# Opening and ending of an attention kernel on eight cores: an earlier identity matrix, another order of the first products, FFN sums by TensorE, last stores on two queues

## The chip, the cores and the metric

The kernel runs on all 8 cores of one Trainium2 chip. Each core computes its own share of the batches (2 of 16) and the cores exchange nothing. The metric is the device time of one execution in microseconds (us), that of the slowest core.

## What is computed

A block of three steps on tokens of width 128, in sequences of 512, all in float32:

```python
x = x + 0.5 * ffn(layernorm(x))      # 8 experts, top 2 of them by softmax(x @ Wr)
x = x + attention(layernorm(x))      # 16 heads of 64, rotary on half of a head, causal
x = x + 0.5 * ffn(layernorm(x))

# ffn, for each token, over its two chosen experts e:  sum of p[e] * (x @ Wi[e]) @ Wo[e]
```

The experts have no nonlinearity in between, so the kernel multiplies the two factors of an expert once, M[e] = Wi[e] @ Wo[e], and then gives every token the product with all eight M[e], weighed by a gate that is 0 for the six that were not chosen.

## The kernel before, in words

One core holds two sequences, batches 0 and 1, of 512 tokens each: 4 tiles (t = 0 to 3) of 128 tokens. The order of the work is written out by hand for each engine, and semaphores tie the engines together. There are three stretches:

- **The opening** (functions named `prologue`): the first norm and FFN of batch 0 with nothing else to overlap it, then the norm before attention and the first projections.
- **The body**: 16 head pairs (8 for each batch), with the FFNs of the other batch spread over them by a table. The change does not touch it.
- **The ending** (`epilogue`): the last attention pair, the last norm and FFN of batch 1, the last two tiles (2 and 3) of the second FFN of batch 0, and the stores.

An FFN needs these steps. VectorE (DVE in the profile) takes the statistics of the tiles and subtracts the mean (`norm_stats`, `norm_apply`); the factor with the standard deviation is multiplied in later. TensorE (PE) transposes the four tiles (`turn`, L406), which needs the identity matrix `ident`. DVE copies the transposed tokens to `xT_full` (L925). PE multiplies them with the router weights `Wr` (`logits`, L416); ScalarE (ACT) copies the logits, and DVE ranks the experts and makes the gates (`rank_experts` from L940 and `gates` to L997), with one exponential by ACT (`route_exp`) in between. The expert products are done with each operand split into a high and a low part, in three matmuls (`split_product`, L386 to L388). For that ACT rounds to the high part (`high`, and `m_higher` for the products M) and DVE subtracts to get the low one (`low`, `m_lower`). Half c = 0 of an `edge` FFN is experts 0 to 3, half c = 1 is experts 4 to 7, and each (tile, half) fills one PSUM bank of 128x512.

The first FFN of batch 0 and the last of batch 1 are the two that stand open, with no attention beside them. In the code they are `edge` 0 and 1. There the eight weighed experts of a tile are summed in two ways: DVE adds the first four to the token tile one after the other (`edge_mix`, L1032, 16 instructions for the four tiles), and ACT scales the other four into an SBUF buffer `Z_edge` (`edge_gate`, L712, 16 instructions), where GpSimd (POOL) adds them up (`edge_sum`, L1305 to L1310), and DVE adds the result to the token tile (L1044, L1047).

In the ending, ACT also scales the 16 parts of batch 0's tiles 2 and 3 (`tail_gate`, L731), and POOL adds these up (`add_up`, L1284 to L1294); the products come from `tail_experts` on PE.

Two kinds of instruction on PE do no work of the problem: `keep_warm` (L393) issues matmuls on zeros, in numbers set by the constants `WARM_...`. They keep TensorE active where it would wait.

Loads go out on two queues, that of SyncE (SP) and that of ACT, in program order. The two halves of the first tokens are first on each. The factors Wi and Wo come in two groups of four experts (`factors_in`); the product of a group is `products(g)` (L592). SP waits for the tokens before it issues the second group.

Of the kernel before, what the change touches and what calls it, by code (L numbers as in the profile page):

```python
# [8 lines left out]
ALU = mybir.AluOpType  # L9
# [3 lines left out]
P = 128  # L13
# [10 lines left out]
QT = S // P  # L24
# [12 lines left out]
WARM_START = 16  # L37
WARM_FULL = 3
WARM_NORM = 31
# [4 lines left out]
WARM_FIRST = 3  # L44
WARM_LAST = 5
WARM_TAIL = 6
# [144 lines left out]
def build(nc, x, w_qkv, w_o, w_r, w_i, w_out, cos_q, sin_q, cos_k, sin_k, ident_d, rank_d, mask_d, out):  # L191
    outer = ExitStack()
    with outer:
# [23 lines left out]
        with ExitStack() as st:  # L217
# [3 lines left out]
            def asem(name):  # L221
# [70 lines left out]
            SHORT = 2  # L292
            Z_edge = Z[:, :, :, :].rearrange("p a e d -> p (a e) d").rearrange("p (t e) d -> p t e d", e=HALF)
# [9 lines left out]
            edge_ready, edge_mixed, edge_read_dve, edge_read_act, edge_added, edge_half_sum, edge_third, edge_done = (  # L303
                asem(n) for n in ("edge_ready", "edge_mixed", "edge_read_dve", "edge_read_act", "edge_added",
                                  "edge_half_sum", "edge_third", "edge_done"))
# [25 lines left out]
            def edge_order(edge):  # L331

                return [(t, c) for c in range(2) for t in range(QT)] if edge == 0 else [(t, c) for t in range(QT) for c in range(2)]

            def edge_count(edge, t, c):
                return edge * QT * 2 + edge_order(edge).index((t, c)) + 1

# [34 lines left out]
            with nc.Block() as block:  # L372

                @block.tensor
                def _(pe):
# [43 lines left out]
                    def edge_experts(w, b, edge, halves=(0, 1)):  # L419

                        for t, c in edge_order(edge):
# [6 lines left out]
                            tok, cols = slice(t * P, (t + 1) * P), slice(c * BANK, (c + 1) * BANK)  # L428
                            split_product(banks[:, EDGE_BANK[u % len(EDGE_BANK)], :], xT_hi[w][:, tok], xT_lo[w][:, tok],
                                          M_hi[:, cols], M_lo[:, cols]).then_inc(edge_ready, 1)  # L430
# [165 lines left out]
                    def prologue():  # L596
# [3 lines left out]
                        products(0)  # L600
# [8 lines left out]
                        both_parts("1", 0, 0)  # L609

# [869 lines left out]
```

## Time and profile before

| | us |
|---|---|
| median of 3 runs | 257.07 |
| lowest and highest of them | 255.99, 257.65 |
| the profiled execution, its own time | 256.27 |
| its span on the slowest core (core 7) | 254.5 |
| spans of the other cores | 252.7 to 253.7 |

The span goes from the first instruction to the last; the execution's own time has 1.8 us more around it. The page gives PE 236.0 us busy (93% of the span), DVE 186.4 (73%), ACT 158.5 (62%) and POOL 125.2 (49%). A row of the timeline is: start in us from the span's start, time taken in us, engine, line, operation, output <- inputs, shapes, and how many were merged; in brackets the idle time before it and what ended that. Matmul records of a float32 product come in two per matmul, those of a transpose in one.

### The profile page before, as it was taken

The numbers are of one execution on the slowest core, as the hardware profiler recorded it, in microseconds if no ns is written. First come the engines' busy times: TensorE is split into PE (matmuls) and PEld (weight loads), VectorE is DVE, ScalarE is ACT, GpSimd is POOL, SyncE is SP. The second block draws the span as 40 slices with busy tenths as digits, with TensorE's granted clock in tenths as the row PEclk, the third lists the DMA queues.
The fourth block names the chain that finished last, engine by engine and source line by source line (L and its number), as shares of the span: only waits on it lengthen the run. The fifth ranks groups of instructions, "written<-read, shape, count | busy, mean of one in ns | idle before, by whom it ended". The sixth has DMA issues, their size and how long they took to land.

```text
span 254.5 us, 4465 instructions; the slowest of 8 cores (252.7 to 254.5 us)
## 1 busy us (share of the span) xinstructions
PE 236.0 (93%) x1418; PEld 157.8 (62%) x1418; DVE 186.4 (73%) x629; ACT 158.5 (62%) x488; POOL 125.2 (49%) x124
## 2 busy tenths in 40 slices
PE   7899987799989999989999999999999999999980
PEld 6688755466555757555766675565758556667760
DVE  3497688776997886987766649778585995753596
ACT  2257238377748365677668676778766679682733
POOL 3035449594649767856280807263543340404854
PEclk9999999999999999999999999999999999999996
DMA  6990000000000000000000000000000000000011
GB/s 99 318 331 24 0 0 1 0 3 1 0 4 0 0 3 1 1 3 0 0 3 0 1 3 1 0 3 0 0 4 0 0 3 1 1 3 0 0 41 41
DMA packets 4326, 5.69 MB, mean 22 GB/s; under 512 B 592, under 2 KB 2896, under 8 KB 4176
## 3 DMA queue, kind: packets, MB, share of 16 engines
q1 hardware_dynamic: 3744, 5.22, 7.2%
q10 hardware_dynamic: 560, 0.20, 0.3%
q8 instruction: 11, 0.18, 0.3%
q14 instruction: 11, 0.09, 0.1%
HBM read 4.89 MB, written 0.52 MB: 21 GB/s over the span
## 4 chain that ended last, share of the span: by engine, by line
PE 78%; DVE 8%; ACT 6%; POOL 3%; DMA 2%; issue 2%; SPq 0%; DVEq 0%; POOLq 0%; ACTq 0%
PE banks L498 16%; PE banks L512 14%; PE banks L532 13%; PE banks L565 6%; PE banks L393 5%; PE banks L474 4%; PE banks L386 4%; PE banks L387 3%; PE banks L388 3%; ACT probs L752 3%; PE banks L478 3%; PE banks L475 3%; DMA probsT<-in_L_ffn_Wo_dram 2%; PE banks L545 2%; ACT probsT L764 2%
## 5 line engine op out<-in xcount | busy, mean ns | idle before, releaser
L752 ACT ACTIVATE probs<-probs,negmax 128x512 f32<-128x512 f32 (+3 forms) x128 | 70.6, 556 | 24.3 <-DVE negmax L1097 24.3
L1097 DVE CUSTOM_DVE_ANT_0 probs<-banks,causal 128x512 f32<-128x512 f32 (+3 forms) x128 | 56.0, 485 | 31.0 <-PE banks L498 30.8
L764 ACT ACTIVATE probsT<-banks 128x512 f32<-128x512 f32 (+3 forms) x128 | 48.6, 435 | 31.3 <-PE banks L512 31.0
L1264 POOL TENSOR_TENSOR rot<-rot,tables 128x512 f32<-128x512 f32 x30 | 38.8, 1293 | 59.4 <-DVE rot L1057 58.2
L512 PEld LDWEIGHTS banks<-ident,probs 128*128 128x128 f32 x320 | 34.9, 141 | 29.5 <-ACT probs L752 14.1
L498 PE MATMUL banks<-rot 64*128 64x512 f32 (+3 forms) x256 | 47.2, 468 | 1.7 <-ACT probsT L764 1.7
L512 PE MATMUL banks<-ident,probs 128*128 128x128 f32 x320 | 46.5, 280 | 0.0
L1270 POOL TENSOR_TENSOR rot<-rot 128x512 f32<-128x512 f32 x30 | 38.4, 1281 | 2.4
L532 PE MATMUL banks<-probsT,V 128*64 128x128 f32 (+3 forms) x256 | 38.2, 439 | 0.4 <-ACT probsT L764 0.4
L498 PEld LDWEIGHTS banks<-rot 64*128 64x128 f32 x256 | 20.8, 185 | 18.4 <-ACT probsT L764 8.7
L752 ACT ACTIVATION_READ_ACCUMULATOR probs<-probs,negmax 128x1 f32 x128 | 24.6, 192 | 0.0
L532 PEld LDWEIGHTS banks<-probsT,V 128*64 128x64 f32 x256 | 15.9, 136 | 13.7 <-issue 10.1
L393 PE MATMUL banks<-zeros 128*128 128x512 f32 x82 | 22.5, 420 | 1.3 <-POOL zeros L1340 1.3
L1284 POOL TENSOR_TENSOR Z<-Z 128x512 f32<-128x512 f32 x8 | 10.5, 1318 | 25.8 <-DVE Z L1013 25.6
L1057 DVE STREAM_SHUFFLE rot<-banks 128x512 f32<-128x512 f32 x30 | 22.1, 736 | 0.0
L1056 DVE TENSOR_TENSOR rot<-banks,tables 128x512 f32<-128x512 f32 x30 | 20.6, 686 | 0.5 <-PE banks L478 0.5
L393 PEld LDWEIGHTS banks<-zeros 128*128 128x128 f32 x82 | 16.2, 203 | 4.8 <-POOL zeros L1340 1.3
L474 PE MATMUL banks<-xT_hi,W_hi 128*128 128x512 f32 x32 | 15.2, 475 | 0.9 <-issue 0.9
L565 PE MATMUL banks<-WoT,OT 128*128 128x128 f32 x128 | 15.7, 276 | 0.0
L565 PEld LDWEIGHTS banks<-WoT,OT 128*128 128x128 f32 x128 | 15.1, 192 | 1.0 <-issue 0.8
L386 PE MATMUL banks<-M_hi,xT_hi 128*128 128x512 f32 x32 | 13.7, 428 | 0.4 <-DVE xT_lo L932 0.4
L1335 POOL TENSOR_TENSOR W_lo<-wn,W_hi 128x512 fp32r<-128x512 f32 x6 | 7.7, 1288 | 10.6 <-DVE gate L997 8.9
(103 smaller groups left out, 340.6 us busy)
## 6 DMA issues: line engine op xcount, KB each, us to landing
wn<-in_L_attn_W_qkv_dram SPq DMA_DIRECT2D x1, 1024.0 KB, 7.9
probsT<-in_L_ffn_Wi_dram SPq DMA_DIRECT2D x2, 256.0 KB, 5.1
probsT<-in_L_ffn_Wo_dram SPq DMA_DIRECT2D x2, 256.0 KB, 5.6
wn<-in_L_attn_W_qkv_dram SPq DMA_DIRECT2D x1, 512.0 KB, 10.4
WoT<-in_L_attn_W_o_dram SPq DMA_DIRECT2D x1, 512.0 KB, 11.0
tables<-in_cos_q_dram SPq DMA_DIRECT2D x1, 256.0 KB, 8.2
tables<-in_sin_q_dram SPq DMA_DIRECT2D x1, 256.0 KB, 8.6
tables<-in_cos_k_dram SPq DMA_DIRECT2D x1, 256.0 KB, 8.7
```

The lines of the kernel that those rows point to most:

```text
L386: pe.matmul(o, l_hi, r_hi, start=True, stop=False)
L393: pe.matmul(o, zeros[:, 0:P], zeros[:, :], start=True, stop=True)
L474: pe.matmul(o, W_hi[:, w, cols], xT_hi[""][:, :], start=True, stop=False)
L498: mm = pe.matmul(unit_bank(pair, u, a)[:, at:at + n], rot[OWN[a], r, 0, q], rot[OWN[a], r, 2, 0:n], start=(i == UNITS[u][0]), stop=(i == U ...
L512: mm = pe.transpose(unit_bank(pair, u, a)[:, to:to + P], probs[:, a, at:at + P], ident[:, :])
L532: mm = pe.matmul(banks[a * DK:(a + 1) * DK, O_BANK, j * P:S], V[:, j, hd * DK:(hd + 1) * DK], probsT[:, a, j, j * P:S], start=(j == QT - 1 ...
L565: mm = pe.matmul(o[:, i * P:(i + 1) * P], OT[:, p, i * P:(i + 1) * P], WoT[:, p, :], start=(p == pairs[0] and (i == 0 or last and i == QT ...
L752: ex = act.activation(probs[:, a, cols], probs[:, a, cols], ACT.Exp, scale=-1.0, bias=negmax[:, a, i:i + 1], accum_out=den[:, p % 2, i, a: ...
L764: cp = act.activation(probsT[:, a, 0:i + 1, i * P:(i + 1) * P], of.rearrange("p (j c) -> p j c", c=P), ACT.Copy)
L1097: mx = dve.tensor_tensor_reduce(probs[:, a, cols], unit_bank(pair, u, a)[:, at:at + (i + 1) * P], causal[:, S - (i + 1) * P:S], -1.0, 3e38 ...
L1264: pool.tensor_tensor(rot[:, r, n + 1, :], rot[:, r, n + 1, :], tables[:, n + 1, :], ALU.mult).then_inc(sin_done, 1)
L1270: pool.tensor_tensor(rot[:, r, n, :], rot[:, r, n, :], rot[:, r, n + 1, :], ALU.add).then_inc(qk_sum, 1)
```

## The change

It has these parts.

1. **Loads.** `ident` moves from second place on the ACT queue to second on the SP queue; `Wr` is now second on ACT. `rank_table` moves from SP to third on ACT. SP no longer waits for the tokens before the second group of factors.
2. **Order on PE in the opening.** 12 filler matmuls instead of 16 come first; the transposes and the logits come ahead of both factor products. 2 fillers stand before and 5 between the factor products, and the 3 behind them are gone.
3. **Experts in tile pairs.** Both open FFNs go through (t0, c0), (t1, c0), (t0, c1), (t1, c1) and then the same for tiles 2 and 3. In the opening the halves were outermost, in the ending the tiles. The third matmul of a split product waits for the low part of the tokens by itself, so that the first two need only the high part.
4. **Sums by TensorE.** `Z_edge` now lies in the idle half of `probsT`. PE adds its parts by multiplying each with `ident` and accumulating in PSUM (`edge_sum`): 4 matmuls of 128x128 for a tile, 2 for tile 0, whose parts POOL adds in pairs first (`edge_pairs`, one instruction). DVE adds two tiles at once from PSUM (`edge_add`, 128x256). The fillers after the opening's FFN fall from 31 to 13.
5. **The ending.** The 6 fillers before the last transposes are gone and those before the logits fall from 5 to 4. ACT scales tile 2 of batch 0 before the last high part and the logits, and tile 3 behind them. POOL adds tile 3 up behind `edge_pairs`. PE waits for the scaled tiles bank by bank and not for both before the last experts.
6. **Stores.** Tiles 0 to 2 of batch 0 go out on SP when tile 2 is done; tile 3 goes out on the ACT queue at ACT's end.

```diff
-WARM_START = 16
+WARM_START = 12
-WARM_NORM = 31
+WARM_NORM = 13
-WARM_FIRST = 3
-WARM_LAST = 5
-WARM_TAIL = 6
+WARM_FACTORS = (2, 5)
+WARM_LAST = 4
+WARM_TAIL = 0
...
-                return [(t, c) for c in range(2) for t in range(QT)] if edge == 0 else [(t, c) for t in range(QT) for c in range(2)]
+                return [(t0 + n, c) for t0 in range(0, QT, 2) for c in range(2) for n in range(2)]
...
-                    def split_product(o, l_hi, l_lo, r_hi, r_lo):
+                    def split_product(o, l_hi, l_lo, r_hi, r_lo, low_parts=lambda: None):
                         pe.matmul(o, l_hi, r_hi, start=True, stop=False)
                         pe.matmul(o, l_hi, r_lo, start=False, stop=False)
+                        low_parts()
                         return pe.matmul(o, l_lo, r_hi, start=False, stop=True)
...
+                            if edge and EDGE_BANK[u] in TAIL_EXPERT_BANK:
+                                pe.wait_ge(tail_gated, TAIL_EXPERT_BANK.index(EDGE_BANK[u]) // 2 + 1)
...
+                    def edge_sum(edge, t0):
+                        for n in range(2):
+                            left = HALF // 2 if t0 + n < PAIRED else HALF
+                            if t0 + n < PAIRED:
+                                pe.wait_ge(edge_paired, edge * PAIRED + t0 + n + 1)
+                            for e in range(left):
+                                if t0 + n >= PAIRED:
+                                    pe.wait_ge(edge_read_act, edge_gated(edge, t0 + n, e if n else HALF - 1))
+                                mm = pe.matmul(edge_sums(t0)[:, n, :], ident[:, :], Z_edge[:, t0 + n, e],
+                                               start=(e == 0), stop=(e == left - 1), skip_group_check=True)
+                        mm.then_inc(edge_half_sum, 1)
...
-                        products(0)
                         pe.wait_ge(ident_in, 16)
                         turn("1", 0, 0)
                         pe.wait_ge(wr_in, 16)
                         logits("1", 0, 0, WARM_FULL)
+                        keep_warm(banks[:, EDGE_BANK[0], :], WARM_FACTORS[0])
+                        products(0)
+                        keep_warm(banks[:, EDGE_BANK[0], :], WARM_FACTORS[1])
                         products(1)
-                        keep_warm(banks[:, EDGE_BANK[0], :], WARM_FIRST)
...
+                        edge_sum(0, 0)
+                        edge_sum(0, 2)
                         keep_warm(banks[:, EDGE_BANK[0], :], WARM_NORM)
...
-                        tail_gate("2", B - 2)
+                        tail_gate("2", B - 2, 0)
                         run(EPILOGUE, B - 1)
+                        tail_gate("2", B - 2, 1)
                         route_exp("2", B - 1, 0)
...
+                    def edge_add(b, edge, t0):
+                        dve.wait_ge(edge_read_dve, edge * QT + t0 + 2)
+                        dve.wait_ge(edge_half_sum, edge * 2 + t0 // 2 + 1)
+                        x_two = X[:, b * QT + t0:b * QT + t0 + 2, :]
+                        dve.tensor_tensor(x_two, edge_sums(t0), x_two, ALU.add).then_inc(edge_done, 1)
...
                     sp.dma_start(X[:, 0:QT // 2, :], tokens[:, 0:QT // 2, :]).then_inc(x_first_in, 16)
+                    sp.dma_start(ident[:, :], ident_d).then_inc(ident_in, 16)
...
-                    sp.wait_ge(x_first_in, 32)
```

The first place is the head of PE's program. `probsT` in it holds the factors, `xn` the normed tokens, `zeros` the fillers' operand. Before:

```order
L393 MATMUL banks<-zeros 128x512 x15
L592 MATMUL banks<-probsT 128x128 [waits factors_a_in]
L592 MATMUL banks<-probsT 128x128 x3
L406 MATMUL banks<-ident,xn 128x128 [waits xn_done,ident_in]
L406 MATMUL banks<-ident,xn 128x128 [waits xn_done] x3
L393 MATMUL banks<-zeros 128x512 [waits wr_in]
L393 MATMUL banks<-zeros 128x512 x2
L416 MATMUL banks<-Wr,xT_full 128x8 [waits full_done]
L416 MATMUL banks<-Wr,xT_full 128x8 x3
L592 MATMUL banks<-probsT 128x128 [waits factors_b_in]
L592 MATMUL banks<-probsT 128x128 x3
L393 MATMUL banks<-zeros 128x512 x3
```

The same place now, from the end of the first fillers to the first expert:

```order
L402 MATMUL banks<-zeros 128x512 x11
L415 MATMUL banks<-ident,xn 128x128 [waits xn_done,ident_in]
L415 MATMUL banks<-ident,xn 128x128 [waits xn_done] x3
L402 MATMUL banks<-zeros 128x512 [waits wr_in]
L402 MATMUL banks<-zeros 128x512 x2
L425 MATMUL banks<-Wr,xT_full 128x8 [waits full_done]
L425 MATMUL banks<-Wr,xT_full 128x8 x3
L402 MATMUL banks<-zeros 128x512 x2
L622 MATMUL banks<-probsT 128x128 [waits factors_a_in]
L622 MATMUL banks<-probsT 128x128 x3
L402 MATMUL banks<-zeros 128x512 x5
L622 MATMUL banks<-probsT 128x128 [waits factors_b_in]
```

The transposes and the logits no longer stand behind the wait for the first factors; both products now stand behind the logits.

The second place is the end of ACT's program, from the last copy of R to the last FFN. Rows that write `Z` scale batch 0's tiles 2 and 3, rows of 128x32 are the logits and the exponential. Before:

```order
L774 ACTIVATE R<-banks 128x512
L731 ACTIVATE Z<-banks,gate 128x128 x16
L690 ACTIVATE xT_hi<-xT_full 128x512
L696 ACTIVATE logit<-banks 128x32
L701 ACTIVATE expo<-shifted 128x32
L712 ACTIVATE Z<-banks,gate 128x128 x16
```

The same place now:

```order
L801 ACTIVATE R<-banks 128x512
L758 ACTIVATE Z<-banks,gate 128x128 x8
L718 ACTIVATE xT_hi<-xT_full 128x512
L724 ACTIVATE logit<-banks 128x32
L758 ACTIVATE Z<-banks,gate 128x128 x8
L729 ACTIVATE expo<-shifted 128x32
L740 ACTIVATE probsT<-banks,gate 128x128 x16
L882 DMA out_dram<-X 128x128
```

The second eight of these scalings now stand behind the high part and the logits.

## Rows read from the trace of the kernel before

**Rows 1.** Chain of waits, opening, core 7: start us, us, what
```profile
1.72 6.24 DMA probsT<-in_L_ffn_Wo_dram
```

**Rows 2.** Timeline of PE, opening, core 7
```profile
1.34 5.51 PE L393 MATMUL banks<-zeros 128*128 128x512 f32 x16 [1.34 <-POOL zeros L1340]
8.01 1.16 PE L592 MATMUL banks<-probsT 128*128 128x128 f32 x8 [1.15 <-DMA probsT<-in_L_ffn_Wo_dram]
9.00 0.60 PE L406 MATMUL banks<-ident,xn 128*128 128x128 f32 x4
...
10.38 1.06 PE L416 MATMUL banks<-Wr,xT_full 128*128 128x8 f32 x8
...
12.97 0.39 PE L386 MATMUL banks<-M_hi,xT_hi 128*128 128x512 f32 x1
...
18.56 7.20 PE L393 MATMUL banks<-zeros 128*128 128x512 f32 x31
25.82 1.01 PE L406 MATMUL banks<-ident,xn 128*128 128x128 f32 x4
```

**Rows 3.** Timeline of DVE, opening, core 7
```profile
5.28 0.87 DVE L912 TENSOR_SCALAR xn<-X,meanvar 128x128 f32<-128x128 f32 x4
9.64 0.69 DVE L925 COPY xT_full<-banks 128x512 f32<-128x512 f32 x1 [3.49 <-PE banks L406]
...
11.78 0.19 DVE L940 TENSOR_REDUCE top<-logit 128x4 f32<-128x32 f32 x1
...
13.81 0.68 DVE L1175 TENSOR_TENSOR M_lo<-banks,M_hi 128x512 fp32r<-128x512 f32 x1
...
15.24 0.19 DVE L997 TENSOR_TENSOR gate<-chosen,inv_scaled 128x32 f32<-128x32 f32 x1
...
23.28 0.29 DVE L867 BATCH_NORM_STATS2 stats<-X 128x6 f32<-128x128 f32 x1
```

**Rows 4.** Timeline of ACT, opening, core 7
```profile
9.20 0.60 ACT L720 ACTIVATE M_hi<-banks 128x512 fp32r<-128x512 f32 x1 [5.65 <-PE banks L592]
...
16.74 4.23 ACT L712 ACTIVATE Z<-banks,gate 128x128 f32<-128x128 f32 x16 [2.49 <-PE banks L388]
```

**Rows 5.** Timeline of PE on core 5, its first row
```profile
1.34 6.80 PE L393 MATMUL banks<-zeros 128*128 128x512 f32 x16 [1.34 <-POOL zeros L1340]
```

**Rows 6.** DMA issues, core 7: tensor, queue, count, KB, median us to landing
```profile
ident<-in_ident_dram ACTq DMA_DIRECT2D x1, 64.0 KB, 6.0
...
Wr<-in_L_ffn_Wr_dram ACTq DMA_DIRECT2D x1, 4.0 KB, 6.4
```

**Rows 7.** Timeline of PE, ending, core 7
```profile
232.06 2.05 PE L565 MATMUL banks<-WoT,OT 128*128 128x128 f32 x16
...
236.74 1.55 PE L393 MATMUL banks<-zeros 128*128 128x512 f32 x6
238.13 0.60 PE L406 MATMUL banks<-ident,xn 128*128 128x128 f32 x4
```

**Rows 8.** Timeline of ACT, ending, core 7
```profile
234.91 4.23 ACT L731 ACTIVATE Z<-banks,gate 128x128 f32<-128x128 f32 x16 [4.05 <-PE banks L388]
```

**Rows 9.** Timeline of DVE, ending, core 7
```profile
234.15 0.43 DVE L1144 TENSOR_TENSOR X<-banks,X 128x256 f32<-128x256 f32 x1
...
241.00 0.17 DVE L940 TENSOR_REDUCE top<-logit 128x4 f32<-128x32 f32 x1
...
245.55 0.19 DVE L997 TENSOR_TENSOR gate<-chosen,inv_scaled 128x32 f32<-128x32 f32 x1
...
251.91 0.29 DVE L1047 TENSOR_TENSOR X<-X,Z 128x128 f32<-128x128 f32 x1
```

**Rows 10.** View of line L943, core 7: ns min/median/max, first and last start
```profile
L943 DVE TENSOR_TENSOR ge<-logit x4: 416/417/1411, 11.9 to 241.1; 128x256 f32<-128x256 f32 x4
```

**Rows 11.** Timeline of POOL, ending, core 7
```profile
240.61 1.61 POOL L1284 TENSOR_TENSOR Z<-Z 128x512 f32<-128x512 f32 x1
```

**Rows 12.** Timeline of SP, ending, core 7
```profile
251.18 1.43 SPq L1429 DMA_DIRECT2D out_dram<-X  x2
```

**Rows 13.** Windows of core 0: busy (x) of PE, PEld, DVE, ACT, POOL; PEclk; DMA; GB/s
```profile
20.00:22.00 2.00, 2.00 (x9) 1.69 (x8) 1.64 (x5) 2.00 (x6) 1.67 (x3) 0.81 0.06 18
```

More of the change, by code:

```diff
@@ L721, in m_higher, with tail_gate @@
                                        ).then_inc(m_high, 1)
[L723 to L725 removed]
+                    def tail_gate(w, b, n):
+                        for t in TAIL_TILES[n:n + 1]:
                             for e in range(E):
@@ L886, in norm_stats @@
                         if early:
-                            st_ = tile_stats(b, QT - 1)
+                            for i in range(QT // 2, QT):
+                                st_ = tile_stats(b, i)
                         for i in range(0 if not early else QT, QT):
@@ L1182, in prologue @@
                         norm_apply("1", 0, 0)
-                        low("1", 0, 0, lambda: m_lower(0))
+                        low("1", 0, 0)
                         dve.wait_ge(rank_in, 16)
                         rank_experts("1", 0, 0)
-                        gates("1", 0, 0, lambda: m_lower(1))
+                        gates("1", 0, 0, lambda: m_lower(0))
+                        m_lower(1)
                         edge_mix("1", 0, 0)
@@ L1389, in epilogue @@
                         pool.wait_ge(xn_done, norms("T2", B - 1, 0) * QT)
-                        for t in TAIL_TILES:
-                            add_up("2", B - 2, 0, t)
-                        edge_sum(1)
+                        add_up("2", B - 2, 0, TAIL_TILES[0])
+                        edge_pairs(1)
+                        add_up("2", B - 2, 0, TAIL_TILES[1])
                     batches(prologue, body, epilogue)
@@ L1415, in _, with store @@
                     o = out.rearrange("b (t p) d -> p b t d", p=P)
-                    def store(b, sh):
-                        sp.wait_ge(summed, tiles("Y2", b, sh, QT - 1))
-                        sp.dma_start(o[:, bass.ds(b + sh, 1), :, :], X[:, bass.ds((b + sh) * QT, QT), :].rearrange(
-                            "p (a t) d -> p a t d", a=1)).then_inc(out_done, 16)
+                    def store(b):
+                        for tiles_ in (slice(0, TAIL_TILES[1]),):
+                            sp.wait_ge(summed, tiles("Y2", b, 0, TAIL_TILES[0]))
+                            sp.dma_start(o[:, b, tiles_, :], X[:, b * QT + tiles_.start:b * QT + tiles_.stop, :]
+                                         ).then_inc(out_done, 16)
                     for b in range(B - 1):
-                        store(b, 0)
+                        store(b)
                     for t in range(0, QT, 2):
-                        sp.wait_ge(edge_done, QT + t + 2)
+                        sp.wait_ge(edge_done, QT // 2 + t // 2 + 1)
                         sp.dma_start(o[:, B - 1, t:t + 2, :], X[:, (B - 1) * QT + t:(B - 1) * QT + t + 2, :]).then_inc(out_done, 16)
-                    sp.wait_ge(out_done, 16 * (B - 1 + QT // 2))
+                    sp.wait_ge(out_done, 16 * (2 * (B - 1) + QT // 2))
 def shape_tables():
```

83 lines of the change are left out of this document (37 added, 46 removed).

## The prediction

> **What bounds the kernel now.** I read the page's engine shares and slices first, then the chain of waits, then the timelines of the engines in the two stretches that the change touches. PE is busy for 93% of the span, so an average says that only PE work counts. But in the opening and the ending much of that is fillers, and one has to read which wait ends last.
>
> In the opening the chain goes through the landing of the second transfer of the first factors: issued at 1.72, landed at 7.96 [rows 1]. Only then can the first product run, at 8.01, and the transposes stand behind it on PE at 9.00, though their input was ready at 6.15 (5.28 + 0.87) [rows 2, 3]. All that follows, the token copy at 9.64, the logits at 10.38, the ranking at 11.78, hangs from that. The gates are done at 15.43, ACT scales from 16.74, PE's last expert ends when the fillers begin at 18.56, and the last statistics end at 23.57 [rows 2 to 4]. So the opening is bound by a load that the transposes do not need.
>
> In the ending the chain goes from PE's 6 fillers at 236.74 to the transposes at 238.13, by the ranking on DVE from 241.00 to the gate at 245.74, and then by scaling and sums to the last addition, which ends at 252.20 [rows 7, 9]. PE's experts are done before ACT needs them. Behind that is the last of the two stores of SP [rows 12]: 2.3 us to the span's end at 254.5.
>
> **The opening, part by part.** I work out core 7 on its own clock first.
> Fillers: 16 took 5.51 us there and 6.80 on core 5 [rows 2, 5]. The chain's pitch at the high clock level (2.4 GHz) is 0.233 (31 fillers in 7.20). 6.80 / 16 is 0.425, the low level (1.2 GHz). So the level rose at about 5.3 us on core 7 and at 8.0 on core 5. With 12 fillers PE is free at 6.85 - 4 x 0.233 = 5.92 on core 7.
> Transposes: input ready at 6.15, `ident` needed by 5.5. It landed at 7.3 before (1.27 + 6.0), `Wr` at 8.2 [rows 6]. Now `ident` follows the tokens on SP (they land at 3.8), with 64 KB and nothing large ahead of it. No row shows this place; the bounds are 4.3 (half a microsecond behind the tokens) and 7.3 as before. I take 5, since the large transfers are issued behind it. `Wr` likewise: 4.5 to 8.2, I take 5.5. The transposes then end at 6.6 and the token copy runs 6.65 to 7.35, 3.0 us earlier.
> Logits at 7.4 (3 fillers lie beside the copy). From logits to ranking took 11.78 - 10.38 = 1.40, so the ranking begins at 8.8. From there to the gate's end took 3.65 with one M_lo in between; now M_lo of group 0 stands there instead of group 1: gate done at 12.45.
> The products are later than before: PE is done with the logits at 8.45, 2 fillers 0.47, product 1.0 to 9.9, 5 fillers 1.17, product 1.0 to 12.1, then M_hi 0.60 and M_lo 0.68 [rows 3, 4] to 13.45. The first two experts need only group 0: 12.1 to 13.5. The other six take 0.70 each (24 matmuls from 12.97 to 18.56), to 17.7, against 18.56 before.
> Sums on PE are new: 14 matmuls of 128x128. The nearest row is the output projection, 16 records of 8 matmuls in 2.05 [rows 7], in stream 0.1237 for a record, 0.2475 for a matmul: 3.5 us. The lower bound is the price of transposes, one record (0.12): 1.7. As each waits for a semaphore, the upper bound is 0.35 (one record's full 0.28 from that same row's shape, rounded up): 4.9. I take 0.2475, the row with the same shape and type; PE is done at 21.2. ACT has scaled the last part by 19.1 (4.23 for 16), so PE ends last here.
> One DVE addition 0.43 [rows 9] and two statistics 0.5: 22.15, against 23.57. That is 1.4 earlier. The 13 fillers (3.0) end at 24.2, as the new transposes get their input, so they cost nothing; they hide nothing either.
> With the clock's rise at 8 us, as on core 5, the 12 fillers end at 6.44, the transposes and fillers after them run at half pace, the logits start at about 8.7, and the 1.4 are gone. A rise at 7 leaves 0.8. The slowest core counts, so I take 0.8, with bounds 0 and 1.5.
>
> What else moves there costs nothing. W_hi and W_lo of the first piece now come behind ACT's scaling, at 19.1 and done by 21.0; they are needed for the projection at about 27, and ACT's other five pieces end by 22.4. The second factors are issued some 1 us earlier and needed 1 us later. `rank_table` is as small as `ident`, is issued behind `Wr` and is first asked for at 8.8; each us that it were later than that would be a us lost.
>
> **The skill's rule on the clock in that place.** On core 0 the granted clock from 20 to 22 us was 0.81 [rows 13], behind eight microseconds of dense experts, in the fillers; in the body it was 1.00. The Trainium skill, "TensorE: Matmul & The Clock Gate", section "Seeing it yourself", says that a peak-current limiter takes a die to 13/16 of the clock once three of its cores run dense matmuls, but not on all-zero operands. The number agrees with this row, the zeros do not, and neither does the body. If the rule held for the experts and sums, it would be rival F.
>
> **The ending.** On core 7's clock; times up to 236.8 stay.
> The 6 fillers before the transposes go; the tokens' last part was ready at 236.8 (235.92 + 0.87) and the transposes began at 238.13 [rows 7]. They now end at 237.35 and the copy at 238.05: 1.4 earlier. Logits 238.3 (4 fillers lie beside the copy), logits copied 239.5.
> ACT: the 16 scalings of 4.23 [rows 8] would have held the high part back until 239.14. In halves, the first eight end at 237.0, the high part follows at 238.1, and the second eight run from 239.5 to 241.6, behind the logits. The exponential can go at 241.6, and its operand is ready by then.
> DVE: the ranking begins at 239.6 and not at 241.0. Before, the way to the gate's end took 4.74 (241.00 to 245.74) [rows 9], against 3.65 in the opening with an M_lo in it that holds the next instruction back by 0.6: 3.05 without it, so 1.7 us of stall. Its comparison alone took 1.41 against 0.42 elsewhere [rows 10], while POOL added up tile 3 [rows 11]. Now POOL waits for `edge_pairs` in that time, since tile 3 stands behind it. Tile 2 still runs until 240.5 and may cost 0.4. From ranking to gate: 3.05 + 0.4, so the gate is done at 243.05, 2.7 earlier. The bounds are 1.4 (the stall stays) and 3.1 (no collision).
> PE experts: (t0, c0) at 239.3, two more to 241.4. The fourth waits for the second eight scalings, 241.65, and the eighth ends at 245.15. The added wait holds four experts behind it, but DVE needs those of tiles 2 and 3 only at 245.2 (ready at 243.75) and ACT at 245.2 (ready at 244.45).
> ACT scales from 243.1 to 247.3. PE sums tiles 0 and 1 (6 matmuls) to 246.65, tile 2 to 247.65, tile 3 to 248.65. One addition of 0.43 for the last two tiles: 249.15, against 252.20. That is 3.05 earlier, with bounds from 1.75 (stall stays) to 4.1 (sums at the price of transposes).
> Stores: the last one is issued on SP as before, with the same 2.3 behind it. POOL's tile 3 now runs from 245.0 to 248.2 (3.2 us, four additions) and its store goes out on ACT at 248.3: 0.9 ahead of the last one, so hidden; it would show if POOL were over 1 us later.
>
> The Trainium skill, "SBUF — State Buffer", section "Who interferes with whom", says that a DVE operation with two SBUF inputs and a GpSimd operation that reads SBUF block each other for the whole instruction. By it the new addition, one input of which is PSUM, is not blocked by tile 3, and the sum stays. No row before has this pair; blocked once, it would cost up to 0.5.
>
> **Sum.** 256.27 - 0.8 - 3.05 = 252.4 for the profiled execution, which lay 0.8 under the median of 257.07. So 253.2 for the median. A measurement of this kernel can tell about 1% from no change, that is 2.6 us: faster is under 254.5.
>
> **The ways it could go.**
> A, the forecast (0.52): 253.2, own range 252.2 to 254.0.
> B, the opening gives nothing (0.20): PE's first matmuls are at the low clock, or `Wr` is still late. For it: core 5 kept the low level to 8.0 [rows 5], and a load of 4 KB took 6.4 us [rows 6]. Against it: the small loads were behind the large ones then. 257.07 - 3.05 = 254.0.
> C, the stall on DVE stays in the ending (0.12): tile 2 is added up a little later than I think and falls on the ranking. The whole 1.7 of stall is 1.3 more than my 0.4: 254.5. For it, tile 2 ends only 0.9 behind the ranking's start; against it, the pair that collided is moved 4 us away.
> D, the sums are cheap (0.08): a matmul with the identity goes at the price of a transpose. Then PE is not last in the ending, 1.0 less there and about 0.5 in the opening: 251.7.
> E, slower: PE stays at the low level through the opening (0.04). The change puts a wait for `Wr` with nothing to do before it. Each us of PE work at the high level is then 1.83 (0.425 / 0.233). Experts, sums and products are 5.6 + 3.5 + 2.0 = 11.1 us, so up to 9.2 more: 253.2 + 9.2 = 262.4. It decides from 3.9 us lost on, that is once 4.7 us of such work go at the low level, until about 17 us. Against it: core 7 sat idle for 1.15 us before 8.01 and its products ran at the high pace all the same [rows 2].
> F, the clock at 0.81 in experts and sums of both stretches (0.04): 9.1 us of PE work in the opening grows by 2.1; in the ending by about 0.8. 256.1.
>
> Range: 251.5 to 255.3. It reaches from a little below D to B and C together (254.0 + 1.3 = 255.3), and leaves out E and F. Faster: A, D, most of B and half of C, 0.81; within 1%: the rest of these and F, 0.14; slower: E and mishaps like it, 0.05.
>
> **What would show it.** In the profile after: the token copy before 7.6 us on cores whose clock rose early (step 1 right); `ident` landing under 5.5; the gate of the opening near 12.5 and the last statistics near 22.2; sums at 0.25 a matmul; L943's fourth instance (now L976) under 0.8 us; the last gate 5.9 to 6.2 us before the last addition's end; the last addition near 249 on a core whose attention ends at 236.8. Wrong would be: PE idle before the logits, matmuls of 128x512 at 0.43 after 9 us, or POOL's tile 3 as the last thing before the last store.

## The result, and the profile after

The changed kernel takes 252.92 us (median of 4 runs, 252.76 to 254.11), against 257.06 for the kernel before: ratio 0.9867, interval 0.9843 to 0.9890. The same kernel once more, on another chip beside the last experiments, gave 252.99 against 257.00 (0.9831, 0.9805 to 0.9858). The profiled execution took 253.02, with spans of 249.2 to 251.2 us; the rows below are of core 0, the slowest.

The opening on PE, in the columns of [rows 2]:

```profile
1.34 5.49 PE L402 MATMUL banks<-zeros 128*128 128x512 f32 x12 [1.34 <-POOL zeros L1368]
6.63 1.04 PE L415 MATMUL banks<-ident,xn 128*128 128x128 f32 x4
...
8.46 1.06 PE L425 MATMUL banks<-Wr,xT_full 128*128 128x8 f32 x8
...
9.91 1.05 PE L622 MATMUL banks<-probsT 128*128 128x128 f32 x8
...
11.95 1.05 PE L622 MATMUL banks<-probsT 128*128 128x128 f32 x8
12.76 0.48 PE L394 MATMUL banks<-M_hi,xT_hi 128*128 128x512 f32 x1
...
18.72 3.29 PE L458 MATMUL banks<-probsT,ident 128*128 128x128 f32 x28
21.76 3.22 PE L402 MATMUL banks<-zeros 128*128 128x512 f32 x13
25.34 1.00 PE L415 MATMUL banks<-ident,xn 128*128 128x128 f32 x4 [0.36 <-DVE xn L951]
```

DVE in the same stretch:

```profile
7.71 0.69 DVE L958 COPY xT_full<-banks 128x512 f32<-128x512 f32 x1 [1.08 <-PE banks L415]
...
13.28 0.19 DVE L1030 TENSOR_TENSOR gate<-chosen,inv_scaled 128x32 f32<-128x32 f32 x1
13.67 0.69 DVE L1208 TENSOR_TENSOR M_lo<-banks,M_hi 128x512 fp32r<-128x512 f32 x1 [0.20 <-ACT M_hi L747]
...
22.11 0.42 DVE L1056 TENSOR_TENSOR X<-banks,X 128x256 f32<-128x256 f32 x1 [0.82 <-PE banks L458]
...
22.80 0.29 DVE L899 BATCH_NORM_STATS2 stats<-X 128x6 f32<-128x128 f32 x1
```

The transposes no longer wait for the factors of [rows 2] and run 2.4 us earlier, at 6.63. The gate, done at 15.43 before [rows 3], is done at 13.47. But the experts end at 18.72, where they ended at 18.56 on core 7 before, and the last statistics end at 23.09, where they ended at 23.57. PE's program is now the nearest bound of the opening: each matmul from 8.46 to 21.76 stands directly behind the one before it, but for a wait of 0.17 behind the second `M_lo`. How little lies behind that bound is shown by e6 below.

ACT in the same stretch, its second eight scalings, which answer to [rows 4]:

```profile
18.22 2.17 ACT L740 ACTIVATE probsT<-banks,gate 128x128 f32<-128x128 f32 x8 [0.56 <-PE banks L397]
```

They end at 20.39, 1.67 behind the experts. Before they ended at 20.97, 2.41 behind them.

The small loads, from the view of DMA issues (KB, us to landing):

```profile
ident<-in_ident_dram SPq DMA_DIRECT2D x1, 64.0 KB, 3.3
...
rank_table<-in_rank_dram ACTq DMA_DIRECT2D x1, 36.0 KB, 7.1
Wr<-in_L_ffn_Wr_dram ACTq DMA_DIRECT2D x1, 4.0 KB, 3.4
```

`ident` took 6.0 and `Wr` 6.4 in [rows 6]. `rank_table`, the third on its queue, landed at 8.9 (1.80 + 7.1), under a microsecond before the ranking at 9.85.

The ending on PE, DVE, ACT and POOL, which answer to [rows 7, 9], then [rows 8, 11]:

```profile
236.30 0.60 PE L415 MATMUL banks<-ident,xn 128*128 128x128 f32 x4
...
237.68 1.06 PE L425 MATMUL banks<-Wr,xT_full 128*128 128x8 f32 x8
...
245.06 3.39 PE L458 MATMUL banks<-probsT,ident 128*128 128x128 f32 x28
```
```profile
235.47 0.87 DVE L945 TENSOR_SCALAR xn<-X,meanvar 128x128 f32<-128x128 f32 x4
236.93 0.69 DVE L958 COPY xT_full<-banks 128x512 f32<-128x512 f32 x1 [0.59 <-PE banks L415]
238.39 1.15 DVE L965 TENSOR_TENSOR xT_lo<-xT_full,xT_hi 128x512 fp32r<-128x512 f32 x1 [0.77 <-ACT xT_hi L718]
239.47 0.17 DVE L973 TENSOR_REDUCE top<-logit 128x4 f32<-128x32 f32 x1
239.56 0.58 DVE L976 TENSOR_TENSOR ge<-logit 128x256 f32<-128x256 f32 x1
240.06 0.45 DVE L979 TENSOR_TENSOR below_top<-logit,top 128x32 f32<-128x32 f32 x1
...
242.75 0.19 DVE L1030 TENSOR_TENSOR gate<-chosen,inv_scaled 128x32 f32<-128x32 f32 x1
...
247.12 0.41 DVE L1056 TENSOR_TENSOR X<-banks,X 128x256 f32<-128x256 f32 x1
248.56 0.42 DVE L1056 TENSOR_TENSOR X<-banks,X 128x256 f32<-128x256 f32 x1 [1.02 <-PE banks L458]
```
```profile
234.46 2.17 ACT L758 ACTIVATE Z<-banks,gate 128x128 f32<-128x128 f32 x8 [4.05 <-PE banks L397]
237.66 0.63 ACT L718 ACTIVATE xT_hi<-xT_full 128x512 fp32r<-128x512 f32 x1 [1.03 <-DVE xT_full L958]
...
238.87 2.17 ACT L758 ACTIVATE Z<-banks,gate 128x128 f32<-128x128 f32 x8
```
```profile
239.08 0.79 POOL L1324 TENSOR_TENSOR Z<-Z 128x128 f32<-128x128 f32 x1
239.94 0.52 POOL L1328 TENSOR_TENSOR X<-X,Z 128x128 f32<-128x128 f32 x1
244.26 0.74 POOL L1338 TENSOR_TENSOR probsT<-probsT 128x256 f32<-128x256 f32 x1 [3.79 <-ACT probsT L740]
...
247.12 0.46 POOL L1324 TENSOR_TENSOR Z<-Z 128x128 f32<-128x128 f32 x1
```

I count the ending from the end of the last `xn` (236.34 here, 236.79 in [rows 9] by 235.92 + 0.87), so that what came before drops out. The gate was done 8.95 behind it and is now done 6.60 behind it; the last addition ended 15.42 behind it and now 12.64. POOL is silent from 240.46 to 244.26, while DVE ranks. Behind the last addition lie 2.2 us to the end of the span, for 2.3 before, so nothing that the stores gave can be seen here.

All times below are such distances, or the median over the eight cores of a mark in the opening. Besides the ratio, which goes by the slowest core, I give the mean span of all cores over the compared runs. It varies less between runs and is set beside that of the kernel before on the same chip (253.50, 253.55 and 254.00 on the three chips). Executions in the slower state, in which a die ran at a lower clock or the time was over 1.5% above the fastest, are left out (two of six in e3, one of ten in e5, three of ten in e8).

| kernel | ratio (interval) | mean span against before | experts end | last statistics | xn to gate | xn to last addition |
|---|---|---|---|---|---|---|
| before | 1 | | 18.51 | 23.50 | 8.95 | 15.42 |
| changed, again | 0.9831 (0.9805 to 0.9858) | -3.84 | 18.41 | 22.77 | 6.60 | 12.64 |
| e1 | 0.9895 (0.9868 to 0.9923) | -2.55 | 18.49 | 22.86 | 7.38 | 13.67 |
| e2 | 0.9939 (0.9923 to 0.9956) | -1.61 | 18.29 | 22.66 | 8.40 | 14.42 |
| e2b | 0.9884 (0.9850 to 0.9918) | -2.95 | 18.29 | 22.66 | 7.61 | 13.63 |
| e7 | 0.9888 (0.9852 to 0.9925) | -2.57 | 18.20 | 23.02 | 7.60 | 13.49 |
| e3 | 1.0091 (1.0059 to 1.0123) | +1.41 | 23.47 | 27.84 | 6.60 | 12.64 |
| e8 | 0.9954 (0.9930 to 0.9978) | -1.47 | 20.53 | 24.89 | 6.60 | 12.64 |
| e5 | 0.9974 (0.9945 to 1.0002) | -1.76 | 20.25 | 24.62 | 6.60 | 12.64 |
| e4 | 0.9925 (0.9898 to 0.9951) | -2.42 | 18.45 | 23.79 | 6.61 | 12.64 |
| e4b | 0.9842 (0.9825 to 0.9859) | -3.53 | 18.35 | 22.70 | 6.59 | 12.62 |
| e6 | 0.9865 (0.9841 to 0.9889) | -3.69 | 18.11 | 22.48 | 6.60 | 12.64 |
| e9 | 0.9863 (0.9837 to 0.9888) | -3.71 | 18.19 | 22.62 | 6.62 | 12.65 |

By the marks the opening gave 0.8 (23.50 to 22.70 in the first profile) and the ending 2.8, together 3.6 of the 3.8 in the mean span. Three parts of the change were undone by no run: the tile pairs, the sums by TensorE in the ending, and the stores on two queues.

### The profile page after: what moved, and what is told of

Same layout as the page of the kernel before. It is cut to its first block, busy times and chain, and to the rows that moved or that the text cites. A ratio compares the mean times of both kernels' runs of the same rounds, so it can differ in the third digit from the quotient of the medians.

```text
span 251.2 us, 4507 instructions; the slowest of 8 cores (249.2 to 251.2 us)
## 1 busy us (share of the span) xinstructions
PE 238.4 (95%) x1449; PEld 160.2 (64%) x1449; DVE 182.8 (73%) x621; ACT 158.6 (63%) x488; POOL 118.8 (47%) x114
## 4 chain that ended last, share of the span: by engine, by line
PE 79%; DVE 7%; ACT 7%; POOL 3%; issue 2%; DVEq 0%; POOLq 0%
PE banks L528 16%; PE banks L542 14%; PE banks L562 13%; PE banks L595 6%; PE banks L402 4%; PE banks L504 4%; PE banks L394 4%; PE banks L395 3%; PE banks L397 3%; ACT probs L779 3%; PE banks L508 3%; PE banks L505 3%; PE banks L575 2%; ACT probsT L791 2%; PE banks L415 2%
## 5 line engine op out<-in xcount | busy, mean ns | idle before, releaser
L402 PE MATMUL banks<-zeros 128*128 128x512 f32 x57 | 17.9, 455 | 1.3 <-POOL zeros L1368 1.3
L402 PEld LDWEIGHTS banks<-zeros 128*128 128x128 f32 x57 | 11.9, 220 | 3.8 <-POOL zeros L1368 1.3
L397 PE MATMUL banks<-M_hi,xT_lo 128*128 128x512 f32 x32 | 12.8, 398 | 0.3 <-DVE xT_lo L965 0.3
```

Source lines behind the costliest of these rows:

```text
L402: pe.matmul(o, zeros[:, 0:P], zeros[:, :], start=True, stop=True)
```

## The experiments

Each is an edit of the changed kernel. Theory 1 is that of the prediction.

### The ending

**e1**, the fillers of before:

```diff
-WARM_LAST = 4
-WARM_TAIL = 0
+WARM_LAST = 5
+WARM_TAIL = 6
```

> The changed kernel with the 6 fillers before the last transposes and 5 (not 4) before the logits, as before. Theory 1 (the fillers were on the path): from the end of the last norm (xn) to the last addition 12.63 us becomes 14.0, as the transposes start 1.4 later; the time rises from 252.9 to about 254.3. Theory 2 (ACT's scaling order was the real stop, the fillers lay beside it): under 0.4 more, about 253.2. Opening unchanged (last statistics at 22.7 on the median core).

The last addition came 1.03 later and not 1.4. On core 0 its DVE rows show why:

```profile
238.17 0.84 DVE L965 TENSOR_TENSOR xT_lo<-xT_full,xT_hi 128x512 fp32r<-128x512 f32 x1 [0.77 <-ACT xT_hi L718]
...
239.03 0.41 DVE L976 TENSOR_TENSOR ge<-logit 128x256 f32<-128x256 f32 x1
239.36 0.18 DVE L979 TENSOR_TENSOR below_top<-logit,top 128x32 f32<-128x32 f32 x1
```

Held back by the fillers, the ranking meets a POOL that is done with tile 2, and these three rows take 1.43 and not 2.18. The gate is therefore only 0.78 later. The fillers cost 1.4 of PE time but hid some 0.7 of stall on DVE. The experts start later too and end later behind the gate, and the sums with them: 6.28 from gate to last addition, not 6.04.

**e2**, both new orders undone (ACT's scaling of tiles 2 and 3, POOL's tile 3), and **e2b**, POOL's alone:

```diff
 # ACT, e2 only
                         tail_gate("2", B - 2, 0)
-                        run(EPILOGUE, B - 1)
                         tail_gate("2", B - 2, 1)
+                        run(EPILOGUE, B - 1)
 # POOL, e2 and e2b
+                        add_up("2", B - 2, 0, TAIL_TILES[1])
                         edge_pairs(1)
-                        add_up("2", B - 2, 0, TAIL_TILES[1])
```

> The changed kernel with ACT scaling tiles 2 and 3 both before the last high part, and POOL adding tile 3 up right behind tile 2, as before; fillers stay out. Theory 1 (both orders matter): the high part starts at once behind ACT's sixteenth scaling, 1.0 later, and the ranking collides with POOL again, some 1.2 more: xn to last addition 12.63 becomes about 14.9, time about 255.1. Theory 2 (only the high part matters, the slow comparison had another cause): 13.6, time 253.9, and the comparison of 128x256 on DVE stays under 0.6 us.

> Only POOL's order in the ending is undone: tile 3 of batch 0 is added up ahead of edge_pairs again, and ACT's scaling stays in halves. Tile 3 is scaled by 241.1 on core 0's clock, so POOL adds it up from 241.0 to 243, beside the second half of the ranking. Theory 1 (two-input DVE work waits while POOL reads SBUF, wherever the two meet): the gate comes 0.6 to 1.3 later, the last addition 13.3 to 13.9 behind the last xn, a time near 253.7. Rival (the 1.77 us that undoing both orders cost were ACT's late high part alone): the last addition stays 12.6 to 12.8 behind the last xn and the time is the changed kernel's.

With both undone, the last addition was 1.78 later; with POOL's alone, 1.0. So POOL's order is worth 1.0, and ACT's another 0.8 where POOL's is undone too; ACT's alone was not undone. POOL and DVE of e2b, core 1:

```profile
239.10 1.30 POOL L1318 TENSOR_TENSOR Z<-Z 128x512 f32<-128x512 f32 x1 [0.74 <-ACT Z L758]
240.48 0.81 POOL L1321 TENSOR_TENSOR Z<-Z 128x256 f32<-128x256 f32 x1
```
```profile
239.93 0.52 DVE L1011 TENSOR_TENSOR rank<-row,col 128x32 f32<-128x32 f32 x1
...
240.59 0.71 DVE L1021 SCALAR_TENSOR_TENSOR inv_scaled<-inv_total,root 128x4 f32<-128x4 f32 x1
...
241.50 0.37 DVE L1030 TENSOR_TENSOR gate<-chosen,inv_scaled 128x32 f32<-128x32 f32 x1
```

Read the ends: POOL's instructions end at 240.40 and 241.29, DVE's at 240.45 and 241.30. A DVE instruction of 0.16 or 0.19 with two SBUF inputs, begun while POOL adds up, ends with POOL's instruction. The gate itself is lengthened as well, by the third of tile 3's additions. Instructions with one input keep their length in the same time: `col` (L999) took 0.68, where it took 0.65 in the changed kernel. One with two inputs that began in the same moment as POOL's second, at 240.48 (`taken`, L1017), kept its 0.19.

The two parts of the ending do not add up by themselves: fillers 1.03, orders 1.78 and the 0.42 from gate to last addition make 3.2, and the whole gave 2.8. ACT's order is worth its 0.8 only once the fillers are gone: before, the 16 scalings ended at 239.14 [rows 8], and ACT then still waited for the token copy that the fillers had held back (core 7):

```profile
239.49 0.63 ACT L690 ACTIVATE xT_hi<-xT_full 128x512 fp32r<-128x512 f32 x1 [0.35 <-DVE xT_full L925]
```

**e7**, no pairs on POOL, four parts for each tile on PE:

```diff
-            PAIRED = 1
+            PAIRED = 0
```

> POOL's two edge_pairs go; TensorE sums four parts for tile 0 too, 16 matmuls and not 14, at 0.218 each by 28 records in 3.05 us. Theory 1 (TensorE ends the sums, in both stretches): in the opening experts' end to last statistics grows from 4.37 to 4.8, since the sums start where the experts end; in the ending the sums can start 0.2 earlier, as they wait for no pair, and end 0.2 later: 12.85 from the last xn. Time 0.4 to 0.7 over the changed kernel. Rival (scaling on ACT ends them): nothing moves, within 0.15 in both stretches.

The opening did as theory 1 said, 4.81 for 4.37 from experts' end to statistics. The ending missed: the gate came 1.0 later. From gate to last addition it took 5.87 for 6.04. Beside e2b, whose gate is as late, the sums end 0.15 sooner without the pairs (5.87 for 6.02), so that the two matmuls cost nothing there. The rows are those of e2b again, on core 0:

```profile
239.71 1.30 POOL L1318 TENSOR_TENSOR Z<-Z 128x512 f32<-128x512 f32 x1 [0.75 <-ACT Z L758]
```
```profile
240.50 0.56 DVE L1011 TENSOR_TENSOR rank<-row,col 128x32 f32<-128x32 f32 x1
```

Without `edge_pairs` nothing holds POOL's tile 3 back, so it runs beside the ranking. So the one instruction `edge_pairs` does its main work in the ending as a brake: the wait ahead of it keeps POOL quiet for 3.8 us.

### The opening

**e3**, the first product ahead of the transposes as before, with the loads as changed, and **e8**, the same with SP's wait for the tokens restored and 16 fillers first:

```diff
 # e3 and e8
                         keep_warm(banks[:, SHARED_BANKS[0], :], WARM_START)
+                        products(0)
...
                         keep_warm(banks[:, EDGE_BANK[0], :], WARM_FACTORS[0])
-                        products(0)
 # e8 only
+                    sp.wait_ge(x_first_in, 32)
...
-WARM_START = 12
+WARM_START = 16
```

> The changed kernel with the first factor product ahead of the transposes again; loads and all else as changed. Theory 1 (the landing of the first factors held the transposes): the token copy goes from 7.1 to about 9.3 us and the last statistics of the opening from 22.7 to 23.4; time about 253.6. Theory 2 (the opening gained by its pairs and sums, not by the order): last statistics within 0.2 of 22.7, time 252.9.

> The run with the first product ahead of the transposes, with SP's wait for the tokens restored before the second factors and 16 first fillers. Theory 1 (without the wait the later loads share the engines and the first factors land over 1 us later; the idle time of PE behind that let the clock fall): product starts at 8.0 as in the kernel before, no low-clock matmuls behind it, last statistics 23.2 to 23.6, time about 253.6. Theory 2 (the late landing came from the identity's place or the chip): product at 9 us or later again and a time over 257.

Both came out later than expected, e3 slower than the kernel before. Core 7 of e3:

```profile
9.36 2.08 PE L622 MATMUL banks<-probsT 128*128 128x128 f32 x8 [3.18 <-DMA probsT<-in_L_ffn_Wo_dram]
```

The product began at 9.36, as the first factors landed, which was 7.96 before [rows 1]. Without SP's wait, the second factors and the projection weights are issued at once; with it restored (e8) the product begins at 8.2 in the median, for 9.2 in e3, so that the sharing of the DMA with them is the likely cause. PE was idle for 3.18 us, and behind it the granted clock was the lower level: the product takes 2.08 and not the 1.16 of [rows 2]. That is the mechanism of rival E, at a place where I had not put it. Seven of the eight cores fell to the low level in e3. On core 1, which did not, the statistics ended at 25.81, on the others at 27.2 to 29.6. With the wait restored (e8), six of eight cores reached the statistics at 24.4 to 25.2, for an expected 23.2 to 23.6: the seven fillers and the second product stand behind the logits there, and I had not counted them. So e3 and e8 show that the product's place ahead of the transposes holds them back (they begin at 10.7 and 9.2 in the median, for 6.4), and not what that place alone is worth.

**e5**, `ident` on the ACT queue again, ahead of `Wr` and `rank_table`:

```diff
+                        act.dma_start(ident[:, :], ident_d).then_inc(ident_in, 16)
                         act.dma_start(Wr[:, :], w_r).then_inc(wr_in, 16)
...
-                    sp.dma_start(ident[:, :], ident_d).then_inc(ident_in, 16)
```

> The changed kernel with the identity back in second place on the ACT queue, Wr third, rank table fourth. Theory 1 (the place of the identity is what lets the transposes go early): identity lands at 7 us or later and Wr at 8 or later, the logits start at 9.0 or later on the median core against 7.9, last statistics 23.6 against 22.7, time 253.8. Theory 2 (a small load lands early wherever it stands once the transposes no longer wait for the factors): last statistics within 0.2 of 22.7.

Over half of the gain went, all that the opening had brought and more (statistics at 24.62). It was for the most part not `ident` that came too late (the transposes began at 6.6 in the median, for 6.4) but `Wr` behind it. On core 0 of e5:

```profile
9.39 1.65 PE L402 MATMUL banks<-zeros 128*128 128x512 f32 x3 [2.66 <-DMA Wr<-in_L_ffn_Wr_dram]
```

On four cores (0, 5, 6 and 7) the granted clock fell to the low level between 8 and 17 us, and their statistics ended at 25.5 to 27.5; on the other four they ended at 23.0 to 23.7.

**e4**, the opening's sums by POOL and DVE as before (14 fillers in place of the 14 matmuls), and **e4b**, the same with two other instructions moved out of the way, the first piece of W_hi ahead of ACT's scaling and its W_lo ahead of POOL's sums:

```diff
 # PE, both
-                        edge_sum(0, 0)
-                        edge_sum(0, 2)
-                        keep_warm(banks[:, EDGE_BANK[0], :], WARM_NORM)
+                        keep_warm(banks[:, EDGE_BANK[0], :], WARM_NORM + 14)
 # ACT, e4b only
-                        edge_gate("1", 0, 0)
...
+                        edge_gate("1", 0, 0)
 # POOL, both
-                        edge_pairs(0)
+                        for t in range(QT):
...
+                                pool.tensor_tensor(z[:, 0:2], z[:, 0:2], z[:, 2:4], ALU.add).then_inc(o_sum, 1)
```

> The changed kernel with the opening's sums made by POOL and DVE as before (14 matmuls replaced by 14 fillers); the ending keeps TensorE's sums. Theory 1 (the sums by TensorE are worth little): behind ACT's last scaling (20.3) come 2.6 us as before, so the last statistics at 22.9 against 22.7, time 253.1. Theory 2 (they are the main gain of the opening): last statistics at 23.5 or later, time 253.7 or more.

> Opening's sums by POOL and DVE, as in the run before, but with the first piece of W_hi ahead of ACT's scaling and W_lo ahead of POOL's sums, as in the kernel before, so that no W_lo of 1.35 us falls on DVE's additions. Theory 1 (in that run W_lo blocked an addition for 1 us; the sums by TensorE themselves give under 0.4): last statistics of the opening about 1.0 behind expert end + 4.4, that is expert end to last statistics 4.6 to 4.8 (it was 5.3 there, 4.4 in the changed kernel). Theory 2 (the sums by TensorE are worth 1 us by themselves): 5.3 again.

e4 lost 1.0 in the opening, e4b nothing. Core 0 of e4, POOL and DVE:

```profile
20.35 1.35 POOL L1372 TENSOR_TENSOR W_lo<-wn,W_hi 128x512 fp32r<-128x512 f32 x1
```
```profile
20.58 1.27 DVE L1083 TENSOR_TENSOR X<-X,probsT 128x128 f32<-128x128 f32 x1
```

The addition of 0.29 was blocked by the weights' low part, not by the sums. So with the pair order in place TensorE's sums are worth nothing by themselves in the opening. What they bring is that DVE's additions read PSUM: the one at 22.11 above took 0.42 beside POOL's low part, which ran from 20.99 to 22.28.

The marks point to what did bring the opening's gain. ACT's last scaling ended 2.4 behind the experts on every core before. It ends 1.66 to 1.70 behind them on all but one core (core 7 of e9, 1.84) of all the runs, each of which has the tile pairs. From there to the last statistics it takes 2.54 to 2.60 before, 2.69 in the changed kernel and 2.66 in e4b. With the pairs, ACT can begin with the third bank of the experts and not with the fifth (at 15.49 on core 0, for 16.74 [rows 4]). So they are the likely source of 0.7. As no run undoes them alone, that is read from the marks and not shown.

**e6**, no fillers around the factor products, and **e9**, e6 and e4b together:

```diff
-WARM_FACTORS = (2, 5)
+WARM_FACTORS = (0, 0)
```

> The changed kernel without the 2 and 5 fillers around the factor products. Theory 1 (the low part of the second product waits for the gates on DVE anyway, so the fillers cost 0.3 at most): last statistics 22.4 to 22.7, experts from the third on still behind DVE's second M_lo at about 13.5, time 252.7 to 252.9. Theory 2 (the fillers are on the path): 1.6 us earlier products give experts ending 1 us or more earlier, last statistics 21.7. Theory 3 (they hold the clock): 128x512 matmuls at 0.43 behind the gap, last statistics 24 or later.

> The opening's sums by POOL and DVE with the first projection's weights out of the way, and no fillers around the factor products. Theory 1 (the two are independent: one frees nothing that the other needs, experts end at 17.3 to 18.3, then 4.35 to the statistics): last statistics median 22.4, the cores' spans average 0.2 to 0.3 under the changed kernel's, time 252.3 to 252.7. Rival (the rest before attention, here the first projection's weights, ends last when the statistics come earlier): no gain over either alone.

e6 gained 0.2 to 0.3 in experts' end and statistics, and no more in the time than its spread hides. The seven fillers hid two other waits of nearly the same length. On core 1 the second product now waits for its factors:

```profile
10.74 1.16 PE L622 MATMUL banks<-probsT 128*128 128x128 f32 x8 [0.78 <-DMA probsT<-in_L_ffn_Wo_dram]
```

Its `M_lo` stands directly behind the gate there (12.70 and 12.81), and no longer waits for ACT's `M_hi`.

e9 gained nothing over either. Five of its cores have their statistics at 22.3 to 22.7, three at 23.9 to 24.9. Core 1 of e9:

```profile
10.95 1.16 PE L622 MATMUL banks<-probsT 128*128 128x128 f32 x8 [2.08 <-DMA probsT<-in_L_ffn_Wo_dram]
12.39 2.08 PE L622 MATMUL banks<-probsT 128*128 128x128 f32 x8 [0.29 <-DMA probsT<-in_L_ffn_Wo_dram]
```

Neither theory had named this: the first factors came late, at 10.95, and the second product went at the low level. Core 0 of e2b waited too, 1.61 us until 11.14, and core 5 of e7, 1.41 us until 11.28. It is probably what the removed wait on SP can cost in the changed kernel itself, whose product otherwise begins at 9.2 to 9.9. That wait restored alone was not tried.

## Why the prediction was right, and where its steps missed

The time was 253.2 by forecast and 252.92 measured, and 252.4 against 253.02 for the profiled execution. Point by point:

- **Loads.** Right: `ident` at 3.8 to 4.8 over the cores (assumed 5), `Wr` at 4 to 5 (assumed 5.5). e5 shows that this term decides: with `Wr` at 7.7 to 9.3, the opening ends 1.1 later than before the change.
- **The opening's path.** The total of 0.8 was met, but by other terms, and that is luck. The step "the experts end at 17.7" failed: 18.39 on core 7, 18.33 in the median, only 0.2 before the 18.51 of the kernel before. Tokens and logits came late by part of this (logits on core 7 at 8.13, not 7.4, as `xn` was ready at 6.95 there and not at 6.15). The eight experts took 5.95, not 5.6, since the pair order asks for the second `M_lo` at the third expert, and DVE makes it behind the gate and behind ACT's `M_hi` of the late product (13.67 above, 0.20 of it a wait for `M_hi`). So a gate that was 2.4 us earlier in the median moved the experts by 0.2: PE's own program was the bound as soon as the load was not, which the sum said. Its fillers took 0.2 to 0.3 of the rest (e6); behind them stand the second factors and DVE's gates.
- **Sums and statistics.** Predicted 4.45 from experts' end to statistics, measured 4.37, by two misses that cancel. The matmul with the identity took 0.217 (21.76 - 18.72 by 14), not 0.2475 and far from the 0.12 of rival D, which is 0.4 less for the 14; and 0.35 passed from the last of them to the addition at 22.11, which the sum had left out. That this replaces a slower way was wrong for the opening: e4b does as well without it. Its part of the gain, 0.6 from 4.99 to 4.37, goes with ACT's scaling, which ends 0.7 sooner behind the experts, and the prediction gave the pair order no price of its own.
- **The ending.** Gate 6.60 behind `xn`, predicted 6.25; gate to last addition 6.04, predicted 6.1; the whole gain 2.8, predicted 3.05. The missing 0.35 is a mis-sized stall: I priced 0.4 for tile 2's additions beside the ranking, which came (`ge` 0.58 for 0.42, `below_top` 0.45 for 0.18), and overlooked the low part ahead of it: `xT_lo` took 1.15, where it takes 0.69 in the opening. The gate's 2.35 divide as follows: the token copy begins 0.59 behind `xn` and not 1.98, which is 1.39; from ranking to gate it takes 3.47 and not 4.74, which is 1.27; and the low part takes 0.30 more than it did. The forecast had 1.4 and 1.3 for the first two. As time gained the fillers are worth 1.0 (e1), POOL's order 1.0 (e2b) and ACT's order 0.8 (e2 against e2b).
- **DVE beside POOL.** Instructions of DVE with two SBUF inputs end with POOL's to 0.05 us in e2b and e7, and POOL's own can be longer beside such work too (in the changed kernel L1324 took 0.79 at 239.08 and 0.46 at 247.12). The DVE addition with one input in PSUM took 0.41 at 247.12 beside POOL's at 247.12. The Trainium skill, "SBUF — State Buffer", section "Who interferes with whom", says that a DVE instruction with two SBUF inputs contends with a GpSimd one that reads SBUF, and that one with at most one SBUF input does not. Both halves agree with this trace, by the numbers before.
- **The rivals.** B did not happen: the first fillers took 5.49, the low pitch, on cores 0 and 3 of the profile, and still their statistics ended at 23.09 and 22.76, against 23.50 in the median before. C did not: of the ranking's stall 0.43 stayed, the 0.4 of the forecast. D is out by the price of a sum. E happened in e3, in e5, and on single cores of e8, e2b and e9, each time behind a DMA wait. F did not: the granted clock on core 0 where it was 0.81 before [rows 13], by the same view:

```profile
18.00:20.00 2.00, 2.00 (x16) 1.84 (x15) 1.68 (x7) 1.78 (x8) 0.00 (x0) 1.00 0.85 296
20.00:22.00 2.00, 2.00 (x19) 2.00 (x19) 0.93 (x5) 2.00 (x6) 1.01 (x1) 1.00 0.08 25
22.00:24.00 2.00, 2.00 (x11) 1.62 (x10) 1.47 (x11) 1.51 (x3) 0.49 (x2) 1.00 0.00 0
```

In the kernel before, the 0.81 stood in the zero fillers, on cores 0 to 3 alone; cores 4 to 7 had 1.00. In the changed kernel all eight have 1.00 there. So have they in e4 and e4b, where 27 fillers follow the experts, as 31 did before: it is not the sums in place of fillers that removed it. Its cause stays open. The Trainium skill, "TensorE: Matmul & The Clock Gate", section "Seeing it yourself", has dense matmuls on three cores of a die as the cause of 13/16 and zeros as harmless. That it took one die whole, some 6 us after the experts began, agrees with this trace. That it stood in zeros does not, unless the experts before had set it off; the experts of the changed kernel set off none.

## What to carry to other kernels

An instruction's place in a program can be worth more than its work: `edge_pairs` adds 0.74 us of work and its removal costs 0.85 (13.49 for 12.64), because the wait in it keeps POOL off SBUF while VectorE does small two-input steps. Before crediting a faster way of summing, look at what else blocked the slow way, and move that. And when a load leaves the critical path, ask which engine's own program is next: 2.4 us of earlier gates moved the experts by 0.2 us here.

## What the runs showed of the hardware that I had not expected

- **One core in some executions stands still once.** On core 0 of the changed kernel, in the body:

```profile
74.82 0.47 PE L504 MATMUL banks<-xT_hi,W_hi 128*128 128x512 f32 x1 [0.91 <-issue]
```

  PE waits for nothing that the trace shows. The body, from its first projection to the last `xn`, takes 208.7 to 208.8 on such a core and 207.4 to 207.8 on the others. In the profile before it was core 7 ([rows 1 to 4] are of it), in the changed kernel core 0, in e1 four cores. In the first two profiles the slowest core, with the stop, lies 1.2 and 1.4 us above the mean of all, and the stop costs 1.3: that is why the mean span compares better here. Its cause stays open.
- **Idle time and the clock.** The length of the last idle time does not tell the level. Behind 2.66 (core 0 of e5, fillers 1.65 for three) and 3.18 us without work (core 7 of e3, product 2.08) PE went at the low level; behind 2.74 us (core 1 of e8) the product took 1.16, the high pace. Behind 0.78 (second product of e6) and 1.15 [rows 2] the pace stayed high; behind 0.82 (core 3 of e9) it fell during the product, which took 1.93. After 1.61 (core 0 of e2b) and 2.08 us (core 1 of e9) the next product went at the high pace, but the one after the second of these took 2.08. In e2's ending two cores (1 and 6) fell to the low level in the experts, at 238.4 on core 1, with no idle time above 0.54 us from 232 on. The granted clock was 0.50 there from 240 to 242, at no cost to the end. What decides stays open.
